# Level outputs of a chunked linear attention as one group of 64-column products, with new orders on all engines

**Profiler page.** The page is one execution under the profiler, slowest core; times in us unless marked ns, Lnnn a source line. Parts: engine busy times, 40 slices in busy tenths (PEclk is TensorE's granted clock), DMA queues, the critical chain, the costliest instruction groups (busy, mean ns, idle before and its releaser), DMA issues. The chain is left out here.

```text
span 2790.1 us, 42861 instructions
## 1 busy us (share of the span) xinstructions
PE 2741.3 (98%) x13558; PEld 1910.1 (68%) x13558; DVE 2247.3 (81%) x5841; ACT 1629.7 (58%) x3649; POOL 1420.1 (51%) x2122
## 2 busy tenths in 40 slices
PE   6999899999999999999999999999999999999999
PEld 5888566666666666666666666666666666666887
DVE  7554689988888999888889998888898999884543
ACT  5111676677666666776666767666766666661110
POOL 0200366666666666665666666656666666661000
PEclk9999999999999999999999999999999999999999
DMA  4500211111112111111121111111211111105000
GB/s 170 196 16 16 79 35 36 35 50 35 49 35 65 55 61 35 50 35 50 35 73 50 58 35 50 35 50 35 80 50 58 35 51 37 50 29 193 16 16 31
DMA packets 90929, 151.03 MB, mean 54 GB/s; under 512 B 9296, under 2 KB 30928, under 8 KB 90192
## 3 DMA queue, kind: packets, MB, share of 16 engines
q1 hardware_dynamic: 90704, 148.29, 16.7%
HBM read 127.02 MB, written 21.23 MB: 53 GB/s over the span
## 5 line engine op out<-in xcount | busy, mean ns | idle before, releaser
L946 POOL TENSOR_TENSOR s<-s,tmp 128x256 f32<-128x256 f32 (+1 forms) x448 | 358.8, 801 | 312.0 <-DVE tmp L1258 276.1
L1611 PE MATMUL ps<-rows_even,standing 128*128 128x512 f32 x1024 | 498.1, 595 | 2.7 <-ACTq L1062 2.7
L1611 PE MATMUL ps<-hT,standing 128*128 128x512 f32 x1024 | 497.4, 593 | 0.0
L946 POOL TENSOR_TENSOR X<-S,D 128x256 f32<-128x256 f32 x384 | 278.8, 726 | 97.2 <-ACT S L1121 73.2
L1654 PEld LDWEIGHTS ps<-Y,S 128*128 128x128 f32 x1536 | 221.3, 191 | 153.1 <-issue 135.5
L946 POOL TENSOR_TENSOR Y<-aT,D 128x256 f32<-128x256 f32 x384 | 280.3, 751 | 0.0
L341 ACT ACTIVATE sig<-up_ps 128x512 f32<-128x512 f32 x88 | 52.6, 597 | 389.8 <-PE up_ps L570 389.8
L946 POOL TENSOR_TENSOR A<-ident,dg 128x512 f32<-128x512 f32 x64 | 66.7, 1041 | 380.3 <-DVE standing L1348 356.9
L1642 PEld LDWEIGHTS ps<-AM,XT 128*128 128x128 f32 x1536 | 211.6, 191 | 64.1 <-issue 60.2
L1258 DVE TENSOR_TENSOR tmp<-ps,D 128x256 f32<-128x256 f32 (+1 forms) x448 | 196.2, 438 | 63.7 <-PE ps L1642 47.6
L1587 PE MATMUL ps<-standing,og 128*128 128x512 f32 x480 | 245.2, 593 | 0.0
(11 more groups left out here) (215 smaller groups left out, 6679.5 us busy)
## 6 DMA issues: line engine op xcount, KB each, us to landing
standing<-in_wk_dram SPq DMA_DIRECT2D x64, 256.0 KB, 2.5
standing<-in_ww_dram SPq DMA_DIRECT2D x64, 256.0 KB, 2.6
standing<-in_wq_dram SPq DMA_DIRECT2D x64, 256.0 KB, 2.7
standing<-in_wv_dram SPq DMA_DIRECT2D x64, 256.0 KB, 2.8
standing<-in_wo_dram SPq DMA_DIRECT2D x64, 256.0 KB, 3.3
wq_dram<-wq SPq DMA_DIRECT2D x3, 2816.0 KB, 20.0
space<-in_w_dram SPq DMA_DIRECT2D x8, 704.0 KB, 11.1
x_sb<-in_x_dram SPq DMA_DIRECT2D x4, 1024.0 KB, 5.6
```

What stands on the lines that cost most here:

```text
L946: return nc.gpsimd.tensor_tensor(out, in0, in1, op)
L1611: mm = nc.tensor.matmul(bank[x][:, :], ck_(slot[x], kk), hT[n // NH % 2][:, kk, :], start=(kk == 0), stop=(kk == KT - 1))
```

**Old kernel.**

| what | value |
|---|---|
| measured time, median of 3 | 2792.84 us (2789.87 to 2795.24) |
| profiled execution | 2791.86 us, span 2790.1 us |
| TensorE busy | 2741.3 us (98%) |
| VectorE busy | 2247.3 us (81%) |
| ScalarE busy | 1629.7 us (58%) |
| GpSimd busy | 1420.1 us (51%) |
| granted TensorE clock | 0.997 |

**Computes.**

```python
def gsa2_scan(q, k, v, w, g, beta):
    ...
    def step(carry, xs):
        Sk, Sv = carry
        q_t, k_t, v_t, w_t, g_t, b_t = xs
        gt = jnp.exp(g_t)
        bw = b_t[:, :, None] * w_t
        Sk = Sk * gt[:, :, None, :] + k_t[..., :, None] * bw[:, :, None, :]
        Sv = Sv * gt[..., None] + bw[..., None] * v_t[:, :, None, :]
        s = jnp.einsum('bhd,bhdm->bhm', q_t, Sk) * SCALE
        a = jax.nn.softmax(s, axis=-1)
        o_t = jnp.einsum('bhm,bhmd->bhd', a, Sv)
        return ((Sk, Sv), o_t)
    ...
x = x + 0.5 * ffn(layernorm(x), w1, w2, w3)
x = x + attn(layernorm(x), ...)      # q, k, v, w: projection, convolution of 4 taps, silu; o: norm, gate, Wo
x = x + 0.5 * ffn(layernorm(x), w1, w2, w3)
```

**Modification.** A level's output was two products of a 128-column source with 128 target columns. It is now four: each takes 64 source columns, works on 64 target columns, and writes 64 of the 128 partitions. Six levels stand in one group behind `project("q", 3)` and `out_rows(..., 0)`, in the order 1, 2, 16, 32, 8, 4; level 64 comes after `project("v", 3)`. Results lie in halves of four banks. The sources of levels 1, 2, 4 and 8 have two buffers. All engines' lists are reordered: among other things GpSimd makes the rows `Y` in the order 2, 8, 16, 32, 4, 64, and VectorE's convolutions, decays and merges change places. The core of the diff:

```diff
+TWICE = (1, 2, 4, 8)
...
+def rows_pat(t, p0, p1, at, *dims):
+
+    part = t[p0:p1, :]
+    return bass.AP(part.tensor, part.offset + at, [list(part.ap[0])] + [list(d) for d in dims])
+
+
+def target_half(t, l, i, j, rows=(0, P)):
+
+    if l == 64:
+        return rows_pat(t, *rows, j * P + i * (P // 2), (1, P // 2))
+    return rows_pat(t, *rows, i * (P // 2) + j * (P // 4), (P, 2), (1, P // 4))
+
+
+def odd_target_half(t, i, j):
+
+    return pat(t, 1 + i * P + j * (P // 2), (HALF - 1, 2), (2, P // 4))
...
-        S = {l: sb(f"S{l}", [P, HALF]) for l in LEVELS}
+        S = [{l: sb(f"S{l}", [P, HALF]) for l in LEVELS}]
+        S += [S[0] | {l: sb(f"S{l}b", [P, HALF]) for l in TWICE}]
...
-            "aT gate x4T a2_8", "A xbT sT a2_4 s8 x16T a2_16 s32", "s0 skT out a2_1 U1",
-            "w v vT s4 s64", "s2 x8T s16 x64T a2_64", "sst x2T a2_2 x32T U2",
-            "k wT o g a2_32 U0", "q kT onT"
+            "aT gate x4T", "A xbT sT s8 x16T s32", "s0 skT out U1",
+            "w v vT s4 s64", "s2 x2T x8T s16 x64T", "sst x32T U2",
+            "k wT o g U0", "q kT onT"
         )) for n in names.split()}
+        for l, (i, half) in {1: (0, 0), 2: (0, 1), 4: (1, 0), 8: (1, 1), 16: (5, 0), 32: (5, 1), 64: (6, 0)}.items():
+            bank[f"a2_{l}"] = psum[i][:, half * HALF:(half + 1) * HALF]
...
                     decay_rows(2, pool_late)
-                    decay_rows(4, pool_late)
                     decay_rows(8, pool_late)
+                    decay_rows(16, pool_late)
                     pool.wait_ge(dve_late, after(DVE_LATE, "rs", u))
                     tt(r1[:, :], rs[:, :], rs[:, :]).then_inc(pool_late, 1)
-                    decay_rows(16, pool_late)
                     decay_rows(32, pool_late)
+                    decay_rows(4, pool_late)
+                    decay_rows(64, pool_late)
...
                 def outputs(l, done):
                     for i in range(2):
-                        last = nc.tensor.matmul(pair_columns(bank[f"a2_{l}"], i), ck_(S[l], i),
-                                                odd_targets(aT, i) if l == 1 else pair_columns(Y[l], i),
-                                                start=True, stop=True)
+                        for j in range(2):
+                            half = (j * (P // 2), (j + 1) * (P // 2))
+                            last = nc.tensor.matmul(target_half(bank[f"a2_{l}"], l, i, j, half),
+                                                    ck_(S[u % 2][l], i)[:, half[0]:half[1]],
+                                                    odd_target_half(aT, i, j) if l == 1 else target_half(Y[l], l, i, j),
+                                                    start=True, stop=True)
                     last.then_inc(done, 1)
...
+                if u >= C:
+                    out_rows(u - C, bank["out"], 0)
+                if late:
+                    pe.wait_ge(act_late, after(ACT_LATE, "aT", u))
+                    outputs(1, pe_late)
                     pe.wait_ge(pool_late, after(POOL_LATE, "y2", u))
                     outputs(2, pe_late)
+                    pe.wait_ge(pool_late, after(POOL_LATE, "y16", u))
+                    outputs(16, pe_late)
+                    pe.wait_ge(pool_late, after(POOL_LATE, "y32", u))
+                    outputs(32, pe_late)
+                    outputs(8, pe_late)
                     pe.wait_ge(pool_late, after(POOL_LATE, "y4", u))
                     outputs(4, pe_late)
```

More of the change, by code:

```diff
@@ L629, in _ @@
             down_tile(NB - 1, MT - 1)
[L632 to L642, removed]
+PE_EARLY = "k w g q wT v x2T kT A x4T x8T vT x16T x32T gate x64T s0 xbT s2 s4 U1 U0 U2 s8".split()
+PE_LATE = "s16 skT s32 sst s64 sT aT a2_1 a2_2 a2_16 a2_32 a2_8 a2_4 a2_64 o onT".split()
+ACT_EARLY = ("acc_k acc_w g acc_q w we xe x h2 sq c2 xt0 ke k h4 c4 acc_v qe q h8 h16 c8 h32 c16 xt2 c32 ve v h64 "
+             "xt4 c64 h128 xt8 xt16 xt32 xt64 xtb St0").split()
+ACT_LATE = "sk sg e1 e3 e2 e0 aT osq".split()
+DVE_EARLY = ("ck1 ck2 ck3 cw1 cw2 cw3 p2 cq1 cq2 cq3 p4 ss p8 cv1 p16 cv2 p32 cv3 kr As p64 at0 am1 at2 vr am2 am4 "
+             "m1 at3 p128 at1 am8 m2 am16 St1 m4 St2 m8 am32").split()
+DVE_LATE = ("m16 m32 am64 mst m64 sx3 sx0 sx1 sx2 mx nms dg1 dg3 dg2 dg0 rs a2_1 a2_2 a2_4 a2_8 a2_16 a2_32 a2_64 "
+            "oss on oge og").split()
+POOL_EARLY = "x1 b1 b2 bne b4 bnp b8 bn b16 b32 b64 zero ad2 ad4".split()
+POOL_LATE = "ad8 ad16 ad32 adst ad64 a2d y2 y8 y16 r1 y32 y4 y64 yst r2 r3 r4 r5".split()
+TWICE = (1, 2, 4, 8)
 BLOCK = [0, 2, 1, 3]
@@ L990, in turn @@
                 if late:
-                    pool.wait_ge(dve_late, after(DVE_LATE, "dg3", u))
+                    pool.wait_ge(dve_late, after(DVE_LATE, "dg0", u))
                     tt(chunks(A2), ident[:, :].rearrange("p (o n) -> p o n", o=1).to_broadcast([P, C, P]),
@@ L1004, in turn @@
                         pool.wait_ge(loaded, 16 * (NB - 1 + C))
-                    pool.wait_ge(act_early, after(ACT_EARLY, "w", n))
-                    pool.wait_ge(pe_late, after(PE_LATE, "a2_1", u))
-                    tt(paired(S[1], 1), sources(w, 1), target_ends(g, 1)).then_inc(pool_early, 1)
+                    pool.wait_ge(act_early, after(ACT_EARLY, "we", n))
+                    tt(paired(S[n % 2][1], 1), sources(w, 1), target_ends(g, 1)).then_inc(pool_early, 1)
                     pool.wait_ge(act_early, after(ACT_EARLY, "x", n))
                     tt(sources(X, 1), sources(w, 1), target_ends(g, 1)).then_inc(pool_early, 1)
-                if late:
-                    decay_rows(64, pool_late)
-                if early:
+                    pool.wait_ge(act_early, after(ACT_EARLY, "c2", n))
+                    pool.wait_ge(dve_early, after(DVE_EARLY, "p2", n))
+                    decay_sources(2)
                     pool.wait_ge(dve_early, after(DVE_EARLY, "ss", n))
                     tt(bn1[:, :], ss[:, :], l2_eps[:, :], ALU.add).then_inc(pool_early, 1)
[L1015 to L1018, removed]
                 if late:
@@ L1022, in turn @@
                     pool.wait_ge(act_early, after(ACT_EARLY, "c4", n))
-                    pool.wait_ge(dve_early, after(DVE_EARLY, "p4", n))
                     decay_sources(4)
+                    pool.wait_ge(pool_early, after(POOL_EARLY, "bne", n))
+                    tt(bn2[:, :], bn1[:, :], mhalf[:, :], ALU.pow).then_inc(pool_early, 1)
                     pool.wait_ge(act_early, after(ACT_EARLY, "c8", n))
-                    pool.wait_ge(dve_early, after(DVE_EARLY, "p8", n))
                     decay_sources(8)
+                    pool.wait_ge(pool_early, after(POOL_EARLY, "bnp", n))
                     tt(bn[:, :], bn2[:, :], beta[n // NH % 2][:, :, n % NH]).then_inc(pool_early, 1)
@@ L1105, in first_tap, with silu_even, silu_odd @@
                                          scale=per_head[:, n % NH, at:at + 1]).then_inc(act_early, 1)
-                def silu_folded(dst, x):
+                def silu_even(dst, x):
                     nc.scalar.activation(two_blocks(dst[:, 0:HALF]), even_chunks(acc[x]),
                                          ACT.Silu).then_inc(act_early, 1)
+                def silu_odd(dst, x):
                     nc.scalar.activation(two_blocks(dst[:, HALF:T]), odd_in(acc[x]),
@@ L1119, in keep_sources @@
                 def keep_sources(l):
-                    nc.scalar.activation(paired(S[l], l), sources(X, l), ACT.Copy).then_inc(act_early, 1)
+                    nc.scalar.activation(paired(S[n % 2][l], l), sources(X, l), ACT.Copy).then_inc(act_early, 1)
                 def pair_rows(l):
@@ L1152, in turn @@
                 if early:
-                    act.wait_ge(pe_early, after(PE_EARLY, "k", n))
                     if n == 0:
                         act.wait_ge(small_full, 16 * SMALL)
+                    act.wait_ge(pe_early, after(PE_EARLY, "k", n))
                     first_tap("k")
+                if n == 0:
+                    first_low_rank(0)
                 if late:
                     act.wait_ge(dve_late, after(DVE_LATE, "nms", u))
+                    exponentials(1)
+                    exponentials(3)
+                    exponentials(2)
                     exponentials(0)
[L1160 to L1164, removed]
                 if early:
@@ L1173, in turn @@
                     nc.scalar.activation(g[:, :], bank["g"][:, :], ACT.Sigmoid).then_inc(act_early, 1)
-                    act.wait_ge(dve_early, after(DVE_EARLY, "cw3", n))
-                    silu_folded(w, "w")
                     act.wait_ge(pe_early, after(PE_EARLY, "q", n))
                     first_tap("q")
[L1178 to L1181, removed]
+                if n == 0:
+                    low_rows(0, 0)
+                    low_rows(0, 1)
+                if early:
+                    act.wait_ge(dve_early, after(DVE_EARLY, "cw3", n))
+                    silu_odd(w, "w")
+                    silu_even(w, "w")
+                    silu_even(X, "w")
```

(214 more changed lines are left out.)

110 lines of the change are left out of this document (22 added, 88 removed).

**Predicted.** TensorE was taken to bound the kernel; 1.5 us saved less 0.5 us of waiting, form changes and VectorE gave 1.0 us a turn, 64 us over 64 turns, taken as 55: 2738 us, range 2700 to 2815 us.

**Effect.** Run time went down by 1.5%.

| | before | after |
|---|---|---|
| median | 2793.78 us (2789.87 to 2795.24, 4 runs) | 2751.2 us (2748.59 to 2751.65, 4 runs) |
| span of the profiled execution | 2790.1 us | 2749.8 us |
| TensorE records | 13558 | 15352 |
| one turn, from one start of aT's transposes to the next | 34.13 us (1407.40 to 1441.53) | 33.38 us (1388.12 to 1421.50) |

The ratio is 0.9848, 95% interval 0.9831 to 0.9865: the kernel is 1.5% faster. Of the 128 by 128 results of a full-width product only the two blocks of 64 by 64 are used in which sources and targets belong together; the half-width form makes just these two.

The account below looks back on a forecast made before the run.

Parts of the forecast that it names:

- The main cause: TensorE's level outputs, 28 a turn: if array halves run side by side, 1.5 of about 3.1 us a turn go.
- The new orders, banks and second buffers: Elsewhere in the turn: the new orders were to remove little, as TensorE hardly waits; no size given.
- the edges of the half-width form: TensorE entering and leaving the half-width form: 0.3 us a turn added, one figure shared with VectorE.
- The wait for GpSimd's rows: Group of six levels, five needing GpSimd's rows: TensorE was to wait an estimated 0.2 us a turn.
- The sum: Whole turn: 1.5 - 0.5 = 1.0 us saved, 64 us over 64 turns, taken as 55 us.
- share of VectorE: VectorE, busy 30.05 us in a turn of 33: included in the 0.3 us a turn for the half-width form's edges.
- the first and last turns gain less: First and last of 64 turns: reason to take 55 us of gain instead of 64 us.
- The rival: Level outputs: halves take turns, 56 records still cost 3.1 us, 0.4 us a turn added, 2818 us; slower overall had 0.28.

**Why the prediction was right on the way and the range, and too high on the gain.**

**The main cause, which the prediction had.** It said that TensorE bounds the turn and that a level output in two halves of the array costs half, 1.5 us a turn. In the kernel before and after TensorE was busy for the whole turn (34.13 and 33.38 us), and two levels fell from 0.89 to 0.46 us. That the halves work at the same time is shown by a run that put both products of every pair into the same half: level 1 rose from 0.28 to 0.52 us and the kernel took 2841.3 us instead of 2751.2. The Trainium skill says in TensorEngine Tiling (Array Packing), Key Properties, that different tiles can execute weight loads and matmuls in parallel. The trace agrees, with 0.46 us for what took 0.89.

**The new orders, banks and second buffers.** The prediction gave them little, because TensorE hardly waited before. With full-width products in the kernel after, all the rest of the change in place, the time was 2793.19 us, 0.9996 of before (0.9986 to 1.0005). In total they are worth nothing measurable. The trace of that run has turns of 34.07 instead of 34.13 us and 4.25 us less from the first head's softmax transposes to the last's, which the start (3.20 us later) and the end (1.05 us longer) take back. GpSimd's and VectorE's operations did get shorter in places (VectorE's first decay product from 904 to 630 ns, GpSimd's 384 products of S into X from 278.8 to 266.5 us in all) and longer in others (64 small GpSimd products from 203 to 584 ns), but neither engine set the end of a turn. Which of them the group needs, no run shows. That the half-width form loses without a group, scattered over the six old places, is the next point.

**The step that was mis-sized: the edges of the half-width form.** The prediction took 0.3 us a turn for entering and leaving that form and for VectorE together. The runs put the edges alone at about 0.65 us for the two groups of a turn. With five of the group's levels fed from the softmax itself, so that their decays were left out and the waits for GpSimd's later rows fell away, a turn took 33.21 us, against 34.07 us with full-width products: 0.86 us of the 1.5 us arrived, so two groups cost 0.64 us, 0.32 each. With half-width products at six scattered places of the kernel before, a turn took 34.62 us, 0.49 us more than the 34.13 us before: six groups cost 1.5 + 0.49, or 2.0 us, 0.33 each, and the kernel took 2825.66 us, slower than before. Two kernels with different orders and different numbers of groups give the same price. TensorE counts as busy in all of it: the full-width product ahead of a group and the one behind it each lasted about 0.1 us longer, and the group's own first and last records the rest. The Trainium skill has a rule in TensorEngine Tiling (Array Packing), Key Properties: "Mode switching requires drain". The trace agrees in that each change of form has its cost, here about 0.33 us for the way in and out; that a drain takes this time is not shown.

**The level that stands alone.** Level 64 is the second group of a turn, with one level. From the three projections ahead of it to the second set of transposes behind it a turn had 3.32 us, and 3.24 us with full-width products: the half-width form of this level lost 0.08 us, while the group of six gained 0.77 us (4.41 to 3.64 us). Level 64 left at full width would give about 5 us over 64 turns, an estimate from these 0.08 us; no run tried it.

**The wait for GpSimd's rows.** The prediction took 0.2 us a turn. Without the wait a turn was 33.21 instead of 33.38 us: 0.17 us. It ends at the rows of level 4, the last that GpSimd makes for the group.

**The sum.** The prediction had 1.5 - 0.5 = 1.0 us a turn. The runs give 1.5 - 0.65 - 0.17 = 0.68 us, and 34.07 - 33.38 is 0.69; no share of VectorE is left in it. The prediction then took 55 us for 64 turns, or 2738 us; the measured gain was 42.6 us, 2751.2 us. Its reason for 55 instead of 64 was that the first and last turns gain less. In the traces they lost: the first head's softmax came 3.3 us later and the stretch behind the last one was 2.55 us longer, against 46.15 us gained between them. How much of the late start is the change's is not settled by single traces: it came at 332.2 and 334.9 us in two kernels with the old orders, and at 335.4 to 338.6 us in four with the new ones.

**The rival.** That the halves take turns, at 2818 us, did not come about; a run that forced it by using one half took 2841.3 us, more than 2818 as the rival, too, had only 0.4 us a turn for switching and waiting.

**What to carry to other kernels.**

Where TensorE bounds a stretch and only the two diagonal blocks of each product's output are used, two half-width products side by side can halve its time. Count the groups, not only the products: each way in and out of the half-width form cost about 0.33 us here, and two levels in one group saved 0.43 us, so a level on its own, which saves 0.22 us, loses, as the single level of this change did. Group them, and then see whether the engine that feeds the group can deliver by its last product.

**What the runs showed of the hardware beyond what was expected.**

- A half-width record of 64 columns started every 0.029 us when its neighbours used the other half (16 in 0.46 us), and every 0.06 us when all used the same half (40 in 2.43 us, the way out of the form included).
- The price of changing the form appears in no wait: TensorE was busy for 34.62 of 34.62 us in a turn of the kernel with six groups. It shows only in the distances between starts, 1.06 us for a projection between two groups that takes 0.86 us elsewhere.
